# Four softmax units first on VectorE, the attention output's add and norm behind them

**Profiler page.** The page is one execution under the profiler, slowest core; times in us unless marked ns, Lnnn a source line. Parts: engine busy times, 40 slices in busy tenths (PEclk is TensorE's granted clock), DMA queues, the critical chain, the costliest instruction groups (busy, mean ns, idle before and its releaser), DMA issues.

```text
span 206.7 us, 5997 instructions
## 1 busy us (share of the span) xinstructions
PE 198.4 (96%) x2417; PEld 188.4 (91%) x2417; DVE 161.3 (78%) x407; ACT 134.7 (65%) x268; POOL 86.5 (42%) x174
## 2 busy tenths in 40 slices
PE   7799998999999999999999999999999999999992
PEld 5598788999999899999998999999989999999992
DVE  1879599679679797998794993744899999997764
ACT  3557847757857858579578564246897977556440
POOL 3495864091081081363010010104789466663420
PEclk9999999999999999999999999999999999999999
DMA  5977594111211212211211100000000011020112
GB/s 182 382 250 199 161 343 111 32 42 35 44 32 35 46 37 46 59 21 35 54 32 36 45 3 0 3 0 0 3 2 0 0 54 51 14 92 0 55 51 101
DMA packets 14204, 13.89 MB, mean 67 GB/s; under 512 B 1888, under 2 KB 12768, under 8 KB 14048
## 3 DMA queue, kind: packets, MB, share of 16 engines
q1 hardware_dynamic: 13888, 13.39, 22.4%
q10 hardware_dynamic: 288, 0.12, 0.3%
HBM read 7.34 MB, written 2.10 MB: 46 GB/s over the span
## 4 chain that ended last, share of the span: by engine, by line
PE 84%; DVE 8%; ACT 3%; DMA 2%; issue 1%; DVEq 1%; SPq 0%; ACTq 0%
PE g_bank L1206 16%; PE g_bank L1192 11%; PE u_bank L1192 8%; PE u_bank L1178 6%; PE u_bank L1240 6%; PE c_bank L1206 4%; PE c_bank L1288 4%; PE o_bank L1255 4%; PE g_bank L1255 4%; PE u_bank L1231 3%; PE u_bank L1206 3%; PE g_bank L1275 2%; DVE probs L815 2%; DVE rowmax L813 2%; PE o_bank L1206 2%; DMA wqkv_raw<-in_w_qkv_dram 2%
## 5 line engine op out<-in xcount | busy, mean ns | idle before, releaser
L300 POOL TENSOR_TENSOR ve<-mv,ln_eps 128x2 f32<-128x2 f32 x16 | 3.1, 195 | 78.5 <-DVE mv L790 78.5
L493 ACT ACTIVATE probs<-probs 128x512 f32<-128x512 f32 x32 | 20.2, 630 | 17.2 <-DVE probs L815 16.7
L815 DVE TENSOR_TENSOR probs<-u_bank,rowmax 128x512 f32<-128x512 f32 x32 | 22.1, 692 | 1.1
L813 DVE TENSOR_REDUCE rowmax<-u_bank 128x8 f32<-128x512 f32 x32 | 21.6, 676 | 0.9 <-PE u_bank L1231 0.9
L501 ACT ACTIVATE probsT<-u_bank 128x512 f32<-128x512 f32 x32 | 18.5, 596 | 4.7 <-PE u_bank L1240 4.7
L1240 PE MATMUL u_bank<-first_sb,probs 128*128 128x128 f32 x128 | 18.7, 275 | 1.2 <-ACT probs L493 1.2
L1240 PEld LDWEIGHTS u_bank<-first_sb,probs 128*128 128x128 f32 x128 | 14.4, 141 | 2.2 <-ACT probs L493 1.8
L787 DVE BATCH_NORM_STATS2 bn<-x_all 128x6 f32<-128x256 f32 x32 | 12.0, 417 | 4.8 <-DMA x_all<-in_x_dram 4.5
L497 ACT ACTIVATE u_bank<-mask_full 128x512 f32<-128x512 f32 x28 | 15.2, 614 | 0.0
L391 POOL TENSOR_TENSOR x_all<-x_all,wqkv_raw 128x512 f32<-128x512 f32 x7 | 9.3, 1336 | 11.5 <-DVE x_all L955 6.7
L1192 PE MATMUL g_bank<-hT_hi,wqkv_hi 128*128 128x256 f32 x64 | 11.5, 301 | 0.4 <-ACT hT_hi L470 0.3
(11 more groups left out here) (284 smaller groups left out, 615.6 us busy)
## 6 DMA issues: line engine op xcount, KB each, us to landing
v_pairs<-v_tok SPq DMA_DIRECT2D x32, 68.0 KB, 2.2
v_all<-in_ctx_dram SPq DMA_DIRECT2D x1, 2048.0 KB, 9.9
k_two<-kT SPq DMA_DIRECT2D x56, 32.0 KB, 2.0
out_dram<-x_all SPq DMA_DIRECT2D x7, 256.0 KB, 2.1
x_all<-in_x_dram SPq DMA_DIRECT2D x1, 1280.0 KB, 10.0
w_raw<-in_weights_dram SPq DMA_DIRECT2D x1, 1032.0 KB, 6.1
x_all<-in_x_dram SPq DMA_DIRECT2D x3, 256.0 KB, 4.7
wqkv_raw<-in_w_qkv_dram SPq DMA_DIRECT2D x3, 256.0 KB, 4.1
```

Source lines behind the costliest of these rows:

```text
L493: act.activation(p[:, :, :, :], p[:, :, :, :], ACT.Exp, scale=ATT_SCALE).then_inc(exp_sb, 1)
L813: dve.tensor_reduce(rowmax[:, j, :], bank, AX_X, ALU.max).then_inc(max_sb, 1)
L815: dve.tensor_tensor(probs[j][:, :, :, :].rearrange("p u h k -> p (u h) k"), bank, rowmax[:, j, :].unsqueeze(2).broadcast_to([P, TPC * KT * ...
```

**Starting point.**

- profiled execution: 208.48 us
- its span in the profile: 206.7 us
- TensorE (PE) busy: 198.4 us, 96%
- VectorE (DVE) busy: 161.3 us, 78%
- ScalarE (ACT) busy: 134.7 us, 65%
- GpSimd (POOL) busy: 86.5 us, 42%
- chain that ended last: PE 84%, DVE 8%, ACT 3%, DMA 2%

**Reference program.**

```python
def _L0_attn_ref(x, W_qkv, b_qkv, W_out, b_out):
    qkv = x @ W_qkv + b_qkv
    q, k, v = (to_blocks(t) for t in jnp.split(qkv, 3, axis=-1))
    scores = jnp.einsum('bhnqd,bhnkd->bhnqk', q, k) * SCALE
    scores = jnp.where(causal, scores, -jnp.inf)
    attn = jax.nn.softmax(scores, axis=-1)
    out = jnp.einsum('bhnqk,bhnkd->bhnqd', attn, v)
    ...
    return out @ W_out + b_out
...
x = x + _L0_attn_ref(_layernorm(x), ...)
x = x + _L0_xattn_ref(_layernorm(x), ctx, ctx, ...)
x = x + _L0_ffn_ref(_layernorm(x), ...)
```

**Modification.** VectorE does all four softmax units in a row (it did the fourth behind the add and the norm's statistics). In the pass i = 0 the statistics of chunk 2 stand behind the fourth unit too. On TensorE the turn of the third unit's probabilities comes ahead of V's product, and the turn of x1n stands between the two value products instead of ahead of both. ScalarE's and GpSimd's orders stay as they are.

```diff
--- before.py
+++ after.py
@@ -854,7 +854,7 @@
                 dve.tensor_tensor(x_all[:, c, :], bank[:, :], x_all[:, c, :], ALU.add).then_inc(x1_sb, 1)
 
             def attention(i):
-                for j in range(3):
+                for j in range(NU):
                     soften(i, j)
                 if i == 0:
                     dve.wait_ge(ld_x2, 16)
@@ -862,7 +862,6 @@
                 else:
                     add_attention(i - 1, g_bank[1])
                     norm2_stats(i - 1)
-                soften(i, 3)
                 if i > 0:
                     norm2(i - 1)
                 v_out(i + 1, g_bank[1])
@@ -1344,21 +1343,20 @@
                 pe.wait_ge(k_sb, i + 2)
                 features(g_bank[0], wqkv, 0, hT, q_ps)
                 turn_probs(i, 1)
+                turn_probs(i, 2)
                 if i > 0:
                     pe.wait_ge(x1_sb, i)
                 tokens(both(g_bank[1]), hT, wqkv, D, 2 * D, v_ps)
-                turn_probs(i, 2)
                 turn_probs(i, 3)
                 if i + 2 < NC:
                     pe.wait_ge(hn_sb, TPC * (i + 3))
                     pe.wait_ge(pT_sb, NU * i + 1)
                     turn(u_bank[0], hn, hT_ps)
+                values_wait(i)
+                values(i, 0, O_BANKS[0])
                 if i > 0:
-                    pe.wait_ge(pT_sb, NU * i + 2)
                     pe.wait_ge(x1n_sb, TPC * i)
                     turn(u_bank[1], x1n, x1nT_ps)
-                values_wait(i)
-                values(i, 0, O_BANKS[0])
                 pe.wait_ge(vt_sb, i + 2)
                 values(i, 1, O_BANKS[1])
                 gated = 0 < i <= IN_PASS
```

**After the run.** The edit cost 3.8% of the run time.

The changed kernel took 216.32 us (median of four executions, 215.38 to 217.39) against 208.47 us before: ratio 1.0376, 95% interval 1.0352 to 1.0400. The median lies between two groups: two executions took 215.4 us at a mean granted clock of TensorE of 1.0, and two took 217.3 and 217.4 us at 0.980 and 0.984. The profiled one took 215.38 us.

A forecast was written before the change was run, and what follows sets the result against it. TensorE was taken to bound the middle passes, its products back to back. Terms -0.3 + 1.1 + 1.2 + 3.9 + 0.9 = 6.8 us on 208.5, less some overlap, gave 215.0 us, range 212.3 to 216.8.

The forecast's parts named there:

- 1.3 us on each of passes 4 to 6: Late x1n turn delays x1nT_hi, masks, x1nT_lo and divisions; scores start 1.2 to 1.4 us late, 3.9 us in all.
- The turn, which it put at 0.44 us: Passes 4 to 6: the x1n turn is added behind the values, its result coming about 1.45 us later.
- masks and divisions both late: Passes 4 to 6: masks end near 86.0 instead of 84.58, the attention turn behind the division ends near 86.3.
- Passes 2, 3 and 7: Gate's product (1.4 us) hides part in passes 2 and 3, leaving 0.6 us each; the seventh loses 0.9 us.
- a removed wait of 0.73 us: Second pass: the fourth turn's wait for the last exponential goes; about 0.3 us remain gained after V's product's wait.
- a wait of 0.8 us of V's product for the add: Second pass: the add stands behind the fourth unit, so V's product waits 0.8 us even behind the third turn.
- The first pass: Norm's statistics move behind the unit, 1.3 us later; hn's turn and the values behind it come 1.1 us later.
- some overlap: Whole kernel: an unsized deduction from 208.5 + 6.8 us, giving 215.0 us.
- The stated other side: Masks and divisions keep their times relative to the scores; only the removed 0.73 us wait counts: 207.8 us; faster 0.04.

The follow-up runs named there:

- the last run: Kernel before with the first pass's fourth unit ahead of the statistics and, in every pass, V's product behind the third turn: median 211.36 us, ratio 1.0107.

**Why the prediction was right, and what it left out.**

**The main cause.** The kernel went from 208.5 to 216.3 us, and the main cause is the new place of the x1n turn on TensorE, between the two value products (the title names only VectorE's part of the change). That one move, made alone in the kernel before, takes it to 214.84 us (+6.35 us), and putting it back in the changed kernel brings 215.4 down to 212.7 us. Where the turn stood, it was nearly free, as the values had to wait then for ScalarE's last copy of turned probabilities: with the turn gone from there, they begin only 0.17 us earlier (10.43 instead of 10.60 us after the scores of the fifth pass). Now TensorE idles for 0.25 us before the values and does the turn afterwards, and ScalarE's copy of its result, VectorE's low part and both divisions start later in a row. The next scores come 4.74 us after the values' start instead of 3.34. The prediction named these steps and they hold: it put 1.3 us on each of passes 4 to 6, and 1.26, 1.23 and 1.17 us were measured. The turn, which it put at 0.44 us, takes 0.6 us behind the values.

**How a pass's 1.2 us divide.** Laying two of the masks and doing the first division ahead of what waits for the turn, with TensorE's order unchanged, shortened the pass from 15.17 to 14.54 us. So half is the wait behind the late turn, and the other half is in the main the turn's own 0.6 us, which no longer lie in the wait for ScalarE. The prediction had masks and divisions both late. In the trace they end 0.08 us apart (89.19 and 89.11), but the chain that held the scores runs through the divisions; that the masks alone would cost less wasn't tried.

**Passes 2, 3 and 7.** Forecast +0.3, +0.6 and +0.9 us, measured +0.31, +0.59 and +1.31. In the seventh the term was sized too small: it loses as much as the fourth, and with the turn moved alone 1.35 us. That pass has no turn of hn left to fill the wait, and TensorE idles for 0.69 us before the values. In the second, with the turn moved alone, 0.59 us were lost, so the rest of the change gains 0.28 us there, as the prediction's 0.3 said. Its way there fails all the same: a removed wait of 0.73 us and a wait of 0.8 us of V's product for the add don't leave 0.3, and the trace shows 0.26 us for that wait. The size of 0.3 came true by luck.

**The first pass.** Forecast +1.1 us, since the statistics behind the fourth unit delay GpSimd's hn. Measured: with this part alone 209.62 us (+1.1), with this part alone undone 214.30 instead of 215.4 us.

**The sum.** The terms gave 6.8 us, from which the prediction took "some overlap" to arrive at 215.0 us. Nothing overlaps: the terms measure 6.95 us, the span grew by 6.9 us, and the stretch behind the last pass took 93.75 us against 93.80. An execution at full clock took 215.4 us.

**What it left out: the clock.** The median is 0.9 us above that, because two of four executions took 217.3 us at a mean clock of 0.98. The prediction had no term for it. The executions of the changed kernel that were slower have no trace. In two kernels near it, one with masks and a division moved and one with only the first pass's order and V's product changed, the traces show TensorE's clock halved (0.50, that is 1.2 GHz) for 6.8 us after the first pass's wait of 1.6 us for hn, and about 2 us lost; that it is the same in the changed kernel rests on its mean clock and its 1.9 us. The long wait is needed as far as the runs go: none of the eight executions with the turn moved alone or with the first pass's order undone fell, and none of the ten of the kernel before that were timed beside the last run, but 9 of 18 did in the four kernels that have the wait and V's product behind the third turn. Whether V's product has a part in it isn't shown. With the first pass's new order alone none of five executions fell, and with V's product moved as well four of six (211.3 to 211.8 us against 209.6), which chance would give about 1 time in 22. The Trainium skill, TensorE: Matmul & The Clock Gate, What's actually happening, says that the clock has two levels and is set by how busy TensorE has been recently; the traces agree on the two levels, 1.00 and 0.50. Recent busy time as far as it was read doesn't tell the kernels apart: with the first pass's order alone and in the changed kernel alike TensorE was busy for 2.00 us from 20 to 22 us of the span and for 0.37 or 0.38 us from 22 to 24.

**What the parts are worth by themselves.** At full clock, put one upon the other: first pass +1.1 us, V's product behind the third turn 0 (209.64 against 209.62 us), VectorE's new order in the later passes +3.0 us (212.7 against 209.64), the x1n turn another +2.7 us. So VectorE's order is a second cause, which the prediction did not have: it makes x1n late, and with the turn ahead of the values TensorE waits for it. With the turn behind the values that wait is hidden (x1n ends at 84.60 in the fifth pass, its turn begins at 85.85), so the two costs don't add up: the turn alone costs 6.35 us, and both with the first pass 6.9. The stated other side, a gain of 0.7 us with masks and divisions keeping their times, failed as they moved with the turn.

**What to carry to other kernels.**

Before an instruction is moved on a full engine, look what it did where it stood: an operation that fills a wait for another engine is nearly free there, and once behind that wait it costs its own time and delays all that follows from it. Follow it through the fixed orders of the other engines: here a copy on ScalarE stood ahead of the masks, and a subtraction on VectorE ahead of the divisions, and the following pass needed what came behind them. Where executions of one kernel fall into two groups, look at the granted clock in short windows behind its largest wait before a cause is looked for in the steady part.

**What the runs showed of the hardware that was not expected.**

- The clock fell to half for 6.8 us after a wait of 1.62 us, while TensorE was busy again, in some executions of a kernel and not in others: 4 of 6 with V's product behind the third turn, 0 of 5 with it ahead, at the same length of the wait.
- A float32 subtract and multiply on VectorE (x1n, two instructions) took 0.73 us in the fifth pass and 1.53 us in the sixth of the changed kernel with the turn put back. In the sixth GpSimd ran a subtraction of 0.91 us beside them. GpSimd ended at 98.54 and VectorE at 98.69. In the kernel before the same pair took 1.40 us in that pass and cost nothing there; with the turn put back in the changed kernel the pass took 15.16 us instead of 14.36. The Trainium skill, SBUF — State Buffer, SBUF: two separate sides, says that VectorE and GpSimd share a pair of ports as an exclusive lock, the loser blocking for the whole instruction, where VectorE's instruction is in a two-port mode or has two inputs in SBUF. The trace agrees with a block: the two ended 0.15 us apart, and in the kernel before the longest of x1n's instructions took 1076 ns and the median one 406. That x1n's instructions are in such a mode no run shows, and a kernel without GpSimd's subtraction wasn't tried.
